# First attention without the 27 products that nothing reads

## The edit

It removes the function `unread` and its two calls: nine products behind the first batch's scores together with the wait for the first batch's values ahead of them, and two behind each of the first three weighing groups of batches 0, 1 and 2, which makes 27. Each has 240 columns in bf16. `weigh` itself still waits for the values.

```diff
                     if c == KD - 1:
                         ins.then_inc(sc_done, 1)
-            if b == 0:
-                pe.wait_ge(v1_done, 1)
-                for _ in range(9):
-                    unread(po_heads[0])
-
-        def unread(heads):
-            c = slice(H0E + 1, 2 * H0E)
-            pe.matmul(heads[:, :, c], ident_b[:], below[:, c].unsqueeze(1).broadcast_to([P, H0, H0E - 1]), start=True, stop=True)
 
         def weigh(u):
...
             if i == NG - 1:
                 last.then_inc(po_done, 1)
-            elif b < NB - 1:
-                for _ in range(2):
-                    unread(po_heads[b % 2])
```

## The program it belongs to

```python
qkv = x @ Wqkv.T + bqkv                    # x: layer-normalised
q = (elu(q) + 1 + 1e-4) / sqrt(16)         # (B, L, 16, 16)
k = elu(k) + 1 + 1e-4
kv_cumsum = cumsum(einsum('blhe,blhf->blhef', k, v), axis=1)
num = einsum('blhe,blhef->blhf', q, kv_cumsum)
den = einsum('blhe,blhe->blh', q, cumsum(k, axis=1))[..., None] + 1e-4
out = (num / den).reshape(B, L, D) @ Wout.T + bout
x = x + layernorm(out) * gamma + beta
...                                        # second attention (softmax over ctx), experts, layer 2
```

## The kernel as it stood

| what | value |
|---|---|
| time, median of 3 runs | 416.12 us (415.61 to 416.43) |
| the profiled execution's own time | 413.09 us |
| its span, slowest core (all cores) | 411.2 us (409.2 to 411.2) |
| TensorE matmul busy | 371.3 us, 90% |
| TensorE weight load busy | 318.3 us, 77% |
| VectorE busy | 262.8 us, 64% |
| ScalarE busy | 196.0 us, 48% |
| mean granted TensorE clock | 0.955 (cores 0.955 to 0.969) |
| unread products in the trace | 27 x 271 ns = 4.6 us by record |

### Its profile

One profiled execution on the slowest core, in us unless ns is written; L12 is line 12 of the kernel. 1 busy time (PEld: TensorE's weight loads), 2 busy tenths in 40 slices (PEclk: granted clock), 3 DMA queues, 4 the chain that ended last, 5 costly groups with the idle time before them and its releaser, 6 DMA issues.

```text
span 411.2 us, 6734 instructions; the slowest of 8 cores (409.2 to 411.2 us)
## 1 busy us (share of the span) xinstructions
PE 371.3 (90%) x2409; PEld 318.3 (77%) x2409; DVE 262.8 (64%) x641; ACT 196.0 (48%) x401; POOL 73.2 (18%) x106
## 2 busy tenths in 40 slices
PE   1989999998999999999995799997997999999663
PEld 1867877798799999999985677787985779998332
DVE  4665866564852333444458566799778968587883
ACT  3561376755322333445564176435346535446562
POOL 5471212110340000000036620103014000000000
PEclk9999999975999999999999599999998999999968
DMA  8993891003625844100343710001035000000001
GB/s 165 243 295 110 259 307 51 2 2 100 231 78 114 284 155 155 51 27 26 129 141 108 219 71 2 0 2 53 2 98 210 0 0 2 2 1 2 0 1 51
DMA packets 15316, 38.51 MB, mean 94 GB/s; under 512 B 3882, under 2 KB 10548, under 8 KB 13108
## 3 DMA queue, kind: packets, MB, share of 16 engines
q1 hardware_dynamic: 14516, 35.99, 28.8%
q0 software_dynamic: 768, 2.10, 1.6%
HBM read 32.58 MB, written 5.51 MB: 93 GB/s over the span
## 4 chain that ended last, share of the span: by engine, by line
PE 53%; DVE 13%; issue 3%; POOL 3%; DMA 2%; ACT 2%; DVEq 0%; ACTq 0%; POOLq 0%
PE ab_ring L1452 7%; PE c_yb L1469 6%; PE c_p L1452 6%; PE d_pj L114 3%; PE e_po L2305 3%; PE d_pj L115 3%; PE e_sc L2276 3%; PE d_pj L116 3%; POOL cy_yg L1062 2%; PE e_pj L114 2%; PE e_pj L115 2%; PE e_pj L116 2%; DMA cy_yg<-moe_outs,cz_slot_row 1%; PE e_pj L2325 1%; PE d_pkv L1863 1%
## 5 line engine op out<-in xcount | busy, mean ns | idle before, releaser
L1062 POOL DMA_INDIRECT cy_yg<-moe_outs,cz_slot_row x8 | 9.9, 1235 | 93.9 <-DMA moe_outs<-ca_xn 92.0
L422 ACT ACTIVATE ab_late_pr<-ab_ring,ab_mx 128x128 f32<-128x128 f32 x64 | 18.3, 378 | 3.0 <-DVE ab_mx L502 3.0
L624 PEld LDWEIGHTS ab_po<-ab_v,ab_wt 128*128 128x128 f32 x128 | 16.0, 191 | 3.1 <-issue 2.9
L502 DVE TENSOR_REDUCE ab_mx<-ab_ring 128x4 f32<-128x512 f32 x16 | 11.0, 690 | 10.9 <-PE ab_ring L639 9.9
L2276 PE MATMUL e_sc<-ee_kt,eq_qt 128*128 128x256 f32 x64 | 16.9, 389 | 0.7 <-DVE el_pr L2181 0.6
L114 PE MATMUL d_pj<-w_attn_hi,d_x_hi 128*128 128x512 f32 x32 | 14.8, 461 | 2.5 <-DVE d_x_lo L1694 2.2
L639 PE MATMUL ab_ring<-ab_km,ab_late_qt 128*128 128x512 f32 x32 | 16.9, 611 | 0.0
L2159 ACT ACTIVATE el_pr<-el_pr 128x512 f32<-128x512 f32 x16 | 10.1, 632 | 13.7 <-DVE el_pr L2181 13.7
L2305 PE MATMUL e_po<-ee_v,el_pt 128*128 128x65 f32 x128 | 16.0, 269 | 0.0
L660 PEld LDWEIGHTS ab_po<-ab_v,ab_wt 128*128 128x128 f32 x128 | 15.9, 198 | 0.0
L660 PE MATMUL ab_po<-ab_v,ab_wt 128*128 128x17 f32 x128 | 15.8, 259 | 0.0
(11 more groups left out here) (454 smaller groups left out, 1121.5 us busy)
## 6 DMA issues: line engine op xcount, KB each, us to landing
cr_resident<-in_moe_w SPq DMA_DIRECT2D x8, 1536.0 KB, 11.3
ca_raw<-in_moe_w SPq DMA_DIRECT2D x2, 1536.0 KB, 16.7
cl_next_raw<-in_attn_w SPq DMA_DIRECT2D x2, 1024.0 KB, 6.0
moe_rows<-ca_xn SPq DMA_DIRECT2D x1, 1920.0 KB, 20.8
cx_xrow<-moe_rows SPq DMA_DIRECT2D x11, 128.0 KB, 3.1
moe_outs<-cu_yrow SPq DMA_DIRECT2D x8, 128.0 KB, 2.0
cn_next_raw<-in_attn_w SPq DMA_DIRECT2D x1, 1024.0 KB, 5.8
cm_next_raw<-in_attn_w SPq DMA_DIRECT2D x1, 1024.0 KB, 5.9
```

The lines of the kernel that those rows point to most:

```text
L422: last = act.activation(pr[:, u % 4, j, :], units[u % 2][:, j, :], ACT.Exp, bias=mx[:, u % 4, j:j + 1])
L624: last = pe.matmul(po_heads[b % 2][:, h, 0:H0E + 1], wt[:, b % 2, 4 * i + n, :], v1[:, b, h, :], start=True, stop=True)
L1062: pool.indirect_dma_start(yg[:, n, :], None, ahead.outs, bass.IndirectOffsetOnAxis(ap=slot_row[:, n:n + 1], axis=0)).then_inc(gathered[b], 16)
```

## Measured

Run time went up by 4.0%.

The changed kernel took 432.37 us (430.6 to 432.89, 4 runs) against 415.87 us (415.61 to 416.43): a ratio of 1.0396, 95% interval 1.036 to 1.0432, or 16.5 us slower. The profiled execution took 430.6 us.

What follows compares the result with a forecast made beforehand. The prediction took TensorE to set the pace in the first attention. From 416.1 us it took 1.7 us for the pairs and added 4 us for the fallen clock: 418.4, rounded to 418.2 us, range 414.1 to 421.5 us.

Steps and rivals of the forecast that it cites:

- That the clock falls behind the unbroken row of weighing products: First attention, first batch: 32 weighing instructions in one go, 3.3 us, drop the clock to 1.2 GHz on at least one core.
- That the nine products ahead of the second batch's scores give nothing: First attention: removing them saves nothing, as TensorE's wait for ScalarE's evacuation only grows from 1.14 to about 2.3 us.
- That the clock is back within one or two batches, eight microseconds: Later batches of the first attention: projections, turns and scores between weighing groups should bring the fallen clock back.
- That a microsecond at half clock loses half of it: First attention after the fall: eight microseconds of mostly column-bound work at half clock lose about 4 us.
- That the pairs cost 1.98 us, of which 1.7 us come back: Between weighing groups: nine pairs at 0.22 us each; some of the saving turns into waits for ScalarE's copies.
- The way to the other side: Dense scores around the short products keep 2.4 GHz on every core, so the pairs are saved: 414.3 us; chance of faster 0.30.

## Looking back

### Why the prediction was right in its direction and wrong in its size

The prediction was 418.2 us with a range of 414.1 to 421.5 us and 0.56 for slower; the kernel took 432.37 us against 415.87 us. The direction was forecast, and so was a fall of the clock as its cause. Two steps failed: that removing the nine products ahead of the second batch's scores gives and costs nothing, and that a fallen clock is back within eight microseconds. The time lies outside the range.

**The main cause.** TensorE's granted clock falls from 2.4 to 1.2 GHz in the first attention of all eight cores, and on the slowest core of the profile stays there for 40.9 us, until nearly 73 us. A core of the same execution that had it back after 3.4 us took 411.6 us, this one 428.7 us. With the 27 products in place but cut from 240 to 16 columns, the kernel took 431.7 us against 415.3 us, as if they had been removed. With 15 of the 27 at full length, those of the first batch, it took 415.3 us. So it is the length of these 15 products, in columns or in time, that kept the clock. They make the long fall rare and don't exclude it: leaving out one chip on which every kernel was slow, the kernel before took over 425 us in 5 of 27 executions, the changed kernel in 4 of 4.

**That the clock falls behind the unbroken row of weighing products: right.** It was read from the kernel before, where a row of 24 instructions with 17 columns at the end of the second attention loses the clock. With the 18 products between the weighing groups alone removed (the pairs), the clock fell behind the row of 32 on five of eight cores, for up to 34 us, and the kernel took 427.1 us against 415.9 us. With the pairs in place it fell there on two of eight cores, for 3.4 us each.

**That the nine products ahead of the second batch's scores give nothing: the step that failed first.** They take no time on the path, as TensorE waits behind them for ScalarE anyway, and by that account removing them is free. With them alone removed the wait went from 1.14 to 2.23 us, the clock fell right behind it on the slowest core, and the kernel took 435.7 us against 415.9 us. The prediction named the longer wait as a help to the fall, but gave it no cost of its own; it is at least as dear as the row.

**That the clock is back within one or two batches, eight microseconds: wrong by a factor of five.** The step argued that scores, turns and projections in the later batches would bring it back. In the profile the clock was back after 3.4 us on cores 1 and 7; the others stayed low for 13 us and more, and core 2 for 40.9 us with TensorE busy throughout. By the Trainium skill, page "TensorE: Matmul & The Clock Gate", section "What's actually happening", the low clock is the default and activity releases it. The runs agree with the direction: longer products in the wait and in the row kept the clock. The table in that section has the full clock come back after a busy stretch. The measurement differs here, as those 40.9 us had matmuls on record in every microsecond, and the measurement decides: the return can't be counted on. The estimate also took one typical core, where the metric takes the slowest of eight: in each of the four executions at least one core was above 425 us, though only 8 of 32 records were.

**That a microsecond at half clock loses half of it: right.** The slowest core was 34.0 us longer at 1.2 GHz than core 1 over the whole execution, and its span was 17.1 us longer: 0.50. With this rate and 40.9 us in place of eight the prediction's sum gives 416.1 - 1.7 + 0.50 x 40.9 = 434.9 us, an estimate 2.5 us above the 432.4 us measured. The term that was mis-sized is the length of the fall: 4 us were put down for it, and by this rate it cost about 20 us.

**That the pairs cost 1.98 us, of which 1.7 us come back: about right, where the clock holds.** Cores that never fell with the pairs removed took 408.0, 408.9 and 408.4 us; the six cores of the kernel before that never fell there took 409.2 to 411.2 us, 1.9 us more by the means. With twelve of the 18 removed, TensorE went from the second batch's scores to the second attention in 47.21 - 27.69 = 19.52 us instead of 46.52 - 26.06 = 20.46 us, 0.94 us less of the 1.3 us counted; the time of the kernel didn't move (ratio 1.0013, 0.998 to 1.0046).

**The way to the other side,** that the scores around the short products keep the clock on every core, gave 414.3 us. It held on no core of the profile.

**What stays open.** Why one core comes back after 3.4 us and another, with the same program, after ten times that, was not tried. It isn't when the core reaches the row: in the profile after the change cores 2 and 7 begin it at 27.72 and 27.71 us and the third batch's scores both at 31.31 us, yet core 2 stays low for 40.9 us and core 7 for 3.4 us. One difference on record is that core 7's clock falls 0.10 us earlier, as the window from 31 to 32 us shows, on core 2 and then on core 7:

```profile
31.00:32.00 1.00, 1.00 (x8) 0.93 1.11 208
31.00:32.00 1.00, 1.00 (x8) 0.88 1.17 234
```

Whether that tenth decides is not shown. Nor is it shown whether the fillers act by their columns or by the time that they fill, as no kernel changed one without the other.

### What to carry to other kernels

A product whose result nobody reads, and even one that only fills a wait, may be what holds TensorE's clock; before it is removed, the granted clock around it should be read core by core, and the kernel run many times. Where a fall can happen, price it by its longest stay and not by its usual one, as the slowest of eight cores sets the time. And ask of each filler by itself: here 15 of the 27, all in the first batch, held the clock in most executions, and the other twelve could go at no measurable change.

### What the runs showed of the hardware that was not expected

A fallen clock stayed at 1.2 GHz for 40.9 us, while TensorE's busy record was 10.00 of 10.00 us, in a code that keeps 2.4 GHz when it enters it at 2.4 GHz: core 1 runs the same products from 36 to 86 us at 1.00.

On one chip the kernel before itself took 436.0 us instead of 416 us. It has no profile there, but those of the four other kernels that ran there show a third level, 0.81, on TensorE, which begins between 16 and 22 us, and behind it falls to 0.50 that last for 40 us on some cores. With the nine products ahead of the second batch's scores removed, core 2 had such a fall there and took 432.2 us at a mean clock of 0.899; core 6 fell for 3.4 us only and took 410.0 us at 0.958.

The Trainium skill, page "TensorE: Matmul & The Clock Gate", section "Seeing it yourself", tells of a peak-current limiter that takes a whole die to 13/16 of the clock once three of its cores run dense products. 13/16 is 0.81, the level of these records. What makes one chip show it in this kernel and another not was not tried.
